# A state-space stage: delta x times B as TensorE products with diagonal matrices instead of a VectorE product

## The edit

Delta x is now made by GpSimd in SBUF (`dx`), turned by TensorE (piece F) and copied by ScalarE to `dxT`, with 64 tokens of one sequence on each half of the partitions. B is turned as well (piece R), and VectorE multiplies it, once a group, with an identity, so that `diag` holds for each pair of sequences and each state a diagonal matrix of B. In each unit TensorE multiplies `dxT` by `diag`: eight products of 64 rows and 128 columns, four on each half of the array, into `pbx`, which has two buffers in PSUM now. VectorE only scans. The order of the columns changes to sequence, state, time; the identity products read `h` with a stride. Two spreads (the new products of a unit) and the sums are staggered: unit u issues the spread of u + 1 and the sum of u - 2. B's rows no longer go through the DMA that copies to all partitions; C's rows are stored by four DMAs a group. `h` has 5 buffers instead of 6, and the tables of the pieces are new.

```diff
-    HB, DB = 6, 4
+    HB, DB = 5, 4
-        bcb = sb("bcb", [P, 2, NST, GT])
+        ccb = sb("ccb", [P, NQ, CQ * GT])
-        pdx = ps("pdx", [P, 2, GT])
-        pbx = ps("pbx", [P, CQ, GT])
+        dx = sb("dx", [P, GT])
+        dxT = sb("dxT", [P, 2, NB // 2, P])
+        id2 = sb("id2", [P, S])
+        diag = sb("diag", [P, 2, NB // 2, NST, S])
+        pbx = ps("pbx", [P, 2, CQ * GT])
...
-        PE_AT = {"Z": (32, 33, 34, 35), "T": (4, 7), "O": (69, 70, 72, 73), "X": (10, 11, 13, 15), "V": (12, 14, 16, 18),
-                 "B": (22,), "D": (25, 28, 29, 30)}
+        PE_AT = {"T": (4, 6), "X": (8, 9, 11, 13), "V": (10, 12, 14, 16), "B": (20,), "R": (22,), "D": (23, 26, 28, 30),
+                 "F": (29, 36, 44, 52), "Z": (15, 27, 31, 35), "O": (69, 70, 72, 73)}
...
+                    elif name == "F":
+                        k = NCH * g + r
+                        pe.wait_ge(sem("dx"), k + 1)
+                        s = pe_takes(pe, name, g, r)
+                        for b in range(NB // 2):
+                            mm = pe.transpose(psw[:, s, P * b:P * (b + 1)], dx[:, P * b:P * b + P], ident[:, :])
...
+                def spread(u):
+
+                    g, k, nq = u // NU, u // NQ, u % NQ
+                    taken(pe, "F", g, k % NCH)
+                    taken(pe, "R", g, 0)
+                    if u >= 2:
+                        pe.wait_ge(sem("scan"), u - 1)
+                    for b in range(NB // 2):
+                        for r in range(2):
+                            half, lo = slice(S * r, S * r + S), GT * r + P * b
+                            mm = pe.matmul(pbx[:, u % 2, lo:lo + P], dxT[half, k % 2, b, :], diag[half, g % 2, b, CQ * nq:CQ * nq + CQ, :].rearrange("p n l -> p (n l)"),
+                                           start=True, stop=True)
+                    mm.then_inc(sem("bx"), 1)
...
-                        mm = pe.matmul(psy[:, k % 2, :], ident[:, :], h[:, u % HB, j, :], start=(nq == 0 and j == 0),
+                        mm = pe.matmul(psy[:, k % 2, :], ident[:, :], h[:, u % HB, :, j, :], start=(nq == 0 and j == 0),
...
+                spread(0)
                 for g in range(NG):
                     for i in range(NU):
+                        u = NU * g + i
+                        if u + 1 < NU * NG:
+                            spread(u + 1)
+                        if u >= 2:
+                            summed(u - 2)
                         for n, q, r in due(PE_AT, g, i):
                             piece(n, q, r)
-                        summed(g, i)
+                for u in range(NU * NG - 2, NU * NG):
+                    summed(u)
...
+                def inputs(g, c):
+                    k = NCH * g + c
+                    q.wait_ge(sem("delta"), k + 1)
+                    q.wait_ge(sem("silu"), g + 1)
+                    if k:
+                        reader_takes(q, "F", (k - 1) // NCH, (k - 1) % NCH)
+                    q.tensor_tensor(paired(dx[:, :]), halves(delta[:, c, :]), halves(xc[:, g % 2, c, :]), ALU.mult).then_inc(sem("dx"), 1)
...
-                    v.tensor_tensor(pbx[:, :, :], bc(pdx[:, (NCH * g + c) % 2, None, :], [P, CQ, GT]), bcb[:, 0, CQ * nq:CQ * nq + CQ],
-                                    ALU.mult).then_inc(sem("bx"), 1)
                     v.wait_ge(sem("bx"), u + 1)
                     v.wait_ge(sem("dA"), u + 1)
                     if u >= HB:
                         v.wait_ge(sem("h_free"), u - HB + 1)
-                    v.tensor_tensor_scan(h[:, u % HB].rearrange("p j n -> p (j n)"), dA[:, u % DB].rearrange("p j n -> p (j n)"),
-                                         pbx[:, :, :].rearrange("p j n -> p (j n)"), 0.0, ALU.mult, ALU.add).then_inc(sem("scan"), 1)
+                    v.tensor_tensor_scan(h[:, u % HB].rearrange("p b j l -> p (b j l)"), dA[:, u % DB].rearrange("p b j l -> p (b j l)"),
+                                         pbx[:, u % 2, :], 0.0, ALU.mult, ALU.add).then_inc(sem("scan"), 1)
...
+                def spread(g, b):
+
+                    s = reader_takes(v, "R", g, 0)
+                    v.wait_ge(sem("id2"), 1)
+                    ins = v.tensor_tensor(diag[:, g % 2, b], bc(id2[:, None, :], [P, NST, S]),
+                                          bc(psw[:, s, 2 * NST * b:2 * NST * b + NST, None], [P, NST, S]), ALU.mult)
```

More of the change, by code:

```diff
@@ L692, in stage_mamba @@
         xnT = sb("xnT", [P, KD, GT])
-        xcp = sb("xcp", [P, NCH, NB, LP])
+        xcp = sb("xcp", [P, 2, NB, LP])
         xc = sb("xc", [P, 2, NCH, GT])
@@ L698, in stage_mamba @@
         dbc = sb("dbc", [DTR + 2 * NST, GT])
-        bcb = sb("bcb", [P, 2, NST, GT])
-        dA = sb("dA", [P, DB, CQ, GT])
-        h = sb("h", [P, HB, CQ, GT])
+        ccb = sb("ccb", [P, NQ, CQ * GT])
+        dA = sb("dA", [P, DB, NB, CQ, S])
+        h = sb("h", [P, HB, NB, CQ, S])
         yz = sb("yz", [P, NCH, GT])
-        pdx = ps("pdx", [P, 2, GT])
-        pbx = ps("pbx", [P, CQ, GT])
+        dx = sb("dx", [P, GT])
[3 more added lines that the diff above has]
+        pbx = ps("pbx", [P, 2, CQ * GT])
         psy = ps("psy", [P, 2, GT])
@@ L712, in stage_mamba, with halves, paired @@
         rows = d["bc_rows"]
-        PE_AT = {"Z": (32, 33, 34, 35), "T": (4, 7), "O": (69, 70, 72, 73), "X": (10, 11, 13, 15), "V": (12, 14, 16, 18),
-                 "B": (22,), "D": (25, 28, 29, 30)}
[L720 to L724, removed]
+        PE_AT = {"T": (4, 6), "X": (8, 9, 11, 13), "V": (10, 12, 14, 16), "B": (20,), "R": (22,), "D": (23, 26, 28, 30),
+                 "F": (29, 36, 44, 52), "Z": (15, 27, 31, 35), "O": (69, 70, 72, 73)}
+        ACT_AT = {"N": (4, 4, 8, 8), "T": (8, 10), "X": (12, 13, 15, 17), "V": (14, 16, 18, 20), "S": (21,), "B": (24,),
+                  "D": (27, 30, 32, 34), "L": (27, 35), "F": (33, 40, 48, 56), "Z": (19, 31, 35, 39), "G": (40,)}
+        POOL_AT = {"A": (26, 34, 35, 36), "M": (26, 35, 42, 50)}
+        DVE_AT = {"R": (23, 23, 24, 24), "O": (70, 71, 73, 74)}
+        YZ = 3
+        def halves(x):
+            return x.rearrange("p (r b l) -> p r b l", r=2, l=S)
+        def paired(x):
+            return x.rearrange("p (b r l) -> p r b l", r=2, l=S)
         def due(table, g, i):
@@ L766, in _ @@
                 for g in range(NG):
-                    sp.wait_ge(sem("rows_stored"), 16 * (g + 1))
+                    sp.wait_ge(sem("rows_stored"), 32 * CQ * (g + 1))
                     for nq in range(NQ):
@@ L770, in _ @@
                             sp.wait_ge(sem("hc"), NU * g - NQ + nq + 1)
[L771 to L774, removed]
+                        sp.dma_start(ccb[:, nq, :], rows[g:g + 1, nq, :].rearrange("o t -> (o t)").partition_broadcast(P)).then_inc(sem("bcast", nq), 16)
             @block.tensor
@@ L797, in piece @@
                         for k in range(KC):
-                            mm = pe.matmul(psw[:, s, :], cdiag[:, r, k, :], xcp[:, r, :, k:k + S], start=(k == 0), stop=(k == KC - 1))
+                            mm = pe.matmul(psw[:, s, :], cdiag[:, r, k, :], xcp[:, r % 2, :, k:k + S], start=(k == 0), stop=(k == KC - 1))
                     elif name == "B":
@@ L807, in piece @@
                         mm = pe.matmul(psw[:, s, :], wdt[:, r * P:(r + 1) * P], dbc[0:DTR, :], start=True, stop=True)
+                    elif name == "R":
+                        taken(pe, "B", g, 0)
+                        s = pe_takes(pe, name, g, r)
+                        for b in range(NB // 2):
+                            mm = pe.transpose(psw[:, s, 2 * NST * b:2 * NST * (b + 1)], dbc[DTR:DTR + 2 * NST, P * b:P * b + P], ident[DTR:DTR + 2 * NST, DTR:DTR + 2 * NST])
+                    elif name == "F":
+                        k = NCH * g + r
+                        pe.wait_ge(sem("dx"), k + 1)
+                        s = pe_takes(pe, name, g, r)
+                        for b in range(NB // 2):
+                            mm = pe.transpose(psw[:, s, P * b:P * (b + 1)], dx[:, P * b:P * b + P], ident[:, :])
                     elif name == "O":
@@ L813, in piece, with summed @@
                     mm.then_inc(sem("psw_ready", s), 1)
-                def summed(g, i):
-                    u, c, nq = NU * g + i, i // NQ, i % NQ
+                def spread(u):
[4 more added lines that the diff above has]
+                        pe.wait_ge(sem("scan"), u - 1)
+                    for b in range(NB // 2):
+                        for r in range(2):
[3 more added lines that the diff above has]
+                    mm.then_inc(sem("bx"), 1)
+                def summed(u):
+                    g, i = u // NU, u % NU
+                    c, nq = i // NQ, i % NQ
                     k = NCH * g + c
@@ L860, in piece @@
                         s = reader_takes(a, name, g, r)
-                        a.activation(xcp[:, r, :, KC - 1:LP], psw[:, s, :].rearrange("p (b l) -> p b l", b=NB), ACT.Copy
+                        if g or r >= 2:
```

(71 more changed lines are left out.)

## The computation

```python
delta, Bm, Cm = split(xc @ W_x.T)            # 64, 16 and 16 columns
delta = softplus(delta @ W_dt.T + b_dt)
deltaA = exp(delta[..., None] * A)
BX = delta[..., None] * Bm[:, :, None, :] * xc[..., None]
h[t] = deltaA[t] * h[t - 1] + BX[t]          # along each sequence, for each channel and state
y = einsum('bldn,bln->bld', h, Cm) + Dp * xc
out = y * silu(z) @ W_out.T
```

## Baseline

| | value |
|---|---|
| time, median of 3 runs | 2619.0 us (2614.22 to 2621.61) |
| the profiled execution, its own time | 2629.02 us |
| span of its trace | 2627.4 us |
| first and last scan of the stage | 385.3 and 881.5 us |
| from 382 to 892 us (510 us), VectorE busy | 483.7 us |
| the same stretch, TensorE busy | 400.5 us |
| the same stretch, GpSimd busy | 321.2 us |
| the same stretch, ScalarE busy | 290.8 us |
| GpSimd's product with C, one unit | 2.357 us |
| granted TensorE clock from 382 to 892 us | 0.94 to 0.97 |

### Its profile

The page is one execution under the profiler, slowest core; times in us unless marked ns, Lnnn a source line. Parts: engine busy times, 40 slices in busy tenths (PEclk is TensorE's granted clock), DMA queues, the critical chain, the costliest instruction groups (busy, mean ns, idle before and its releaser), DMA issues. The chain is left out here.

```text
span 2627.4 us, 39898 instructions
## 1 busy us (share of the span) xinstructions
PE 1977.3 (75%) x11402; PEld 1365.3 (52%) x11403; DVE 1627.7 (62%) x3531; ACT 984.1 (37%) x2859; POOL 1184.1 (45%) x983
## 2 busy tenths in 40 slices
PE   5699968787886648988868999788636799997310
PEld 5378723242432337666436888567521678776100
DVE  6599639999999684222764777555579333332633
ACT  1477546757573211332015777423310222222000
POOL 1488416656565302555003555355300444453674
PEclk9699979999999856898968999899855899999655
DMA  7700031303030104665331101000040788899332
GB/s 217 260 16 16 4 118 41 129 0 129 0 129 0 43 12 146 193 200 150 113 97 37 34 30 34 27 1 1 29 144 0 222 279 277 269 261 218 100 115 82
DMA packets 163241, 274.28 MB, mean 104 GB/s; under 512 B 28658, under 2 KB 95195, under 8 KB 162916
## 3 DMA queue, kind: packets, MB, share of 16 engines
q1 hardware_dynamic: 108644, 186.21, 22.3%
q0 software_dynamic: 24320, 58.81, 8.6%
q10 hardware_dynamic: 30144, 27.62, 3.1%
HBM read 222.94 MB, written 56.90 MB: 107 GB/s over the span
## 5 line engine op out<-in xcount | busy, mean ns | idle before, releaser
L954 POOL TENSOR_TENSOR b_h<-b_h,b_bcb 128x1024 f32<-128x1024 f32 x128 | 301.7, 2357 | 183.0 <-DVE b_h L996 182.1
L1350 POOL DMA_INDIRECT m1x_xb<-scratch_xn,m_tok x192 | 181.5, 945 | 357.0 <-issue 282.9
L822 PE MATMUL b_psy<-b_h,ident 128*128 128x512 f32 x512 | 262.2, 639 | 101.9 <-POOL b_h L954 101.7
L996 DVE TENSOR_TENSOR_SCAN b_h<-b_dA,b_pbx 128x1024 f32<-128x1024 f32 x128 | 292.6, 2286 | 4.4
L822 PEld LDWEIGHTS b_psy<-b_h,ident 128*128 128x128 f32 x512 | 92.8, 196 | 256.1 <-POOL b_h L954 151.4
L1448 DVE TENSOR_TENSOR m1x_hT<-m1x_sg,m1x_psh 128x128 f32<-128x128 f32 x192 | 55.2, 288 | 268.3 <-issue 135.0
L1388 PE MATMUL m1x_psh<-m1x_xe,m1x_w 128*128 128x128 f32 x1536 | 208.8, 280 | 14.3 <-DMA m1x_w<-in_m_w 11.7
L1413 ACT ACTIVATE m1x_xe<-m1x_psx 128x256 f32<-128x256 f32 x192 | 73.6, 383 | 384.1 <-DVE m1x_yb L1458 249.3
L923 ACT ACTIVATE b_dA<-b_delta,b_A 128x504 f32<-128x504 f32 x256 | 167.5, 706 | 109.3 <-DVE b_h L996 100.9
L1388 PEld LDWEIGHTS m1x_psh<-m1x_xe,m1x_w 128*128 128x128 f32 x1536 | 189.0, 194 | 20.7 <-issue 13.4
L1709 POOL TENSOR_TENSOR x_s<-x_s,x_rs 128x1024 f32<-128x1024 f32 x64 | 121.2, 1893 | 134.0 <-DVE x_rs L1876 133.9
(11 more groups left out here) (414 smaller groups left out, 4589.4 us busy)
## 6 DMA issues: line engine op xcount, KB each, us to landing
m1x_w<-in_m_w SPq DMA_DIRECT2D x192, 256.0 KB
b_bcb<-scratch_bc_rows SPq DMA_DIRECT2D x64, 512.0 KB, 4.8
scratch_y<-m1x_yb ACTq DMA_DIRECT2D x192, 128.0 KB
m0x_w<-in_m_w SPq DMA_DIRECT2D x64, 368.0 KB
scratch_y<-a_clear SPq DMA_DIRECT2D x16, 768.0 KB
m0c_yg<-scratch_y SPq DMA_DIRECT2D x16, 768.0 KB, 4.6
a_c<-in_ctxT SPq DMA_DIRECT2D x16, 512.0 KB, 3.4
m0x_w<-in_m_w SPq DMA_DIRECT2D x64, 128.0 KB
```

The costliest lines, as they stand in the source:

```text
L822: mm = pe.matmul(psy[:, k % 2, :], ident[:, :], h[:, u % HB, j, :], start=(nq == 0 and j == 0), stop=(nq == NQ - 1 and j == CQ - 1))
L954: q.tensor_tensor(hs, hs, bcb[:, 1, CQ * nq:CQ * nq + CQ], ALU.mult).then_inc(sem("hc"), 1)
L996: v.tensor_tensor_scan(h[:, u % HB].rearrange("p j n -> p (j n)"), dA[:, u % DB].rearrange("p j n -> p (j n)"), pbx[:, :, :].rearrange("p ...
L1350: g.indirect_dma_start(out=xb[:, j, :], out_offset=None, in_=xn, in_offset=bass.IndirectOffsetOnAxis(ap=tok[:, b:b + 1], axis=0)).then_inc ...
```

## Forecast, written ahead of the run

TensorE was to bound the loop: 94 us of units and 44 us of other work a group, 511 us over four groups after deductions, plus 3 us of start: 514 against 504 us, so 2630 us, range 2588 to 2690 us.

## Measured

The kernel now needs 1.7% more time.

The kernel became slower: 2668.93 us (median of 9 runs, 2660.25 to 2672.39) against 2624.55 us (10 runs, 2614.22 to 2631.91), a ratio of 1.0166 with a 95% interval of 1.0146 to 1.0185. The profiled execution took 2666.31 us, its span is 2664.6 us.

A forecast was written before the change was run, and what follows sets the result against it.

The forecast's parts named there:

- VectorE and GpSimd would no longer set the pace: In the loop: VectorE needs some 2.3 us a unit plus small work, GpSimd stays at 2.36 us, TensorE sets the pace.
- the two halves run beside each other: TensorE's eight new products take 0.86 us a unit; one after the other, 110 us more, chance one in ten.
- going to the halves and back costs 0.36 us a unit: On TensorE, in each unit: moving between the full array and strips adds 0.36 us, read from an earlier trace.
- Its two parts: TensorE's switching: 1.10 us to the next start instead of 0.86 before the strips, and 0.97 instead of 0.85 on them.
- The rival that the switch hides behind running products: In TensorE's loop: switching between full array and halves costs nothing, 46 us less, about 2585 us; no separate chance given.
- The sum of the loop: TensorE's four groups: 552 us, less 34 us run before the loop and 7 us behind it, 511 us.
- 2.94: TensorE's time per unit in us: identity products 1.72, new products on two halves 0.86, switching 0.36.
- The estimate of 44 us a group for the other pieces: TensorE's other work in a group of 32 units, with the new turns: 44 us.
- The longer start: Before the loop: product, turn, copy and first spread add some 3 us.

## Review

### Why the prediction had the direction and the limit right, and the size too small

The main cause: the change takes 1.23 us a unit from VectorE, which set the pace, and gives TensorE, which was busy for 398 of the loop's 504 us already, 1.28 us a unit more. With the change TensorE needs 3.00 us for a unit of spread and sums and is busy for 140.96 us of a stretch of 143; a group of 32 units takes 142.8 us instead of 126.7. Three runs moved only TensorE's products and the time followed: with four products of 128 columns on the whole array in place of the eight on halves (half of the outputs left out, the columns' time the same) a group took 132.7 us and the kernel 2628.59 us, with eight of 64 columns on the whole array 159.1 and 2735.07, with all eight on one half 169.4 and 2775.80 (one run of each of these two). Against 142.8 and 2668.93 that is 4.0 us of the kernel for each us of a group, with four groups.

Point by point:

- That VectorE and GpSimd would no longer set the pace: right in the main. VectorE waits 158.8 us for the new products, and the sums never wait for GpSimd. One exception was not foreseen: the diagonal matrices. VectorE makes four of them a group, of 1.21 us each, ahead of two scans, and TensorE then waits for a buffer, 2.0 us in each of the last three groups. With 2.6 us on the first two scans of the loop and 0.4 us near its end, TensorE waits 9.1 us for scans in all.
- That the two halves run beside each other: right. The prediction read it from products on four strips in another stage. With all products on one half the spread took 0.89 us longer, where 0.86 were expected.
- That going to the halves and back costs 0.36 us a unit: nearly right, and in part by luck. With the halves taken away a unit fell from 3.00 to 2.61 us, so 0.39 us, and the kernel from 2668.93 to 2628.59 us, level with the kernel before. Each way takes about half of it: on the way in, 0.52 us pass from the last record of the sums to the spread instead of 0.43, and some 0.2 between the spread's first two pairs of records instead of 0.11; on the way back, 0.53 between the first two records of the sums instead of 0.43. The prediction read its price where products of a single row, and not of the whole array, follow on the strips. Its two parts (0.24 ahead of the strips, 0.12 at their start) both belong to the way in, and the way back wasn't in it; a dearer way in made up for that. The rival that the switch hides behind running products is out. The Trainium skill, page "TensorEngine Tiling (Array Packing)", section "Tiling Modes", says that changing the tiling mode drains TensorE, while tiles of one mode run independently; the trace agrees with both, with 0.39 us for the pair of changes, and 16 records in 1.09 us on two halves against 1.98 on one.
- The sum of the loop, 511 us from the first spread to the last sum: too small, and the first step that failed. It measured 530 us, from 399.8 to 930.1. A unit is 3.00 us and not 2.94 (0.06 x 128 = 8 us), and TensorE's waits for scans (9 us, 6 of them behind the diagonal matrices) had no term at all. The estimate of 44 us a group for the other pieces nearly held: 44.8 us in the group from 675 to 818 us, from start to next start without the waits, which makes up the rest.
- The longer start, some 3 us: the second step that failed. The first scan came 16.2 us later. The first input product came 2.7 us later, which isn't the change's doing: the last products of the stage before this one, which the change leaves alone, already started at 326.06 us instead of 322.85. The other 13.5 us are the chain from there to the first scan, 56.2 us instead of 42.7. The trace shows three things in it: TensorE's wait behind the diagonal matrices for 3.81 us, three Z pieces that the new table puts ahead of the first spread, two of them mostly at half clock (granted 0.57 and 0.62 of 2.4 GHz, behind waits of TensorE of 3.81 and 2.02 us; they took 3.41 and 3.06 us for what takes 1.88 at full clock), and the copy of the turned delta x behind ScalarE's first exponentials. With two of the Z pieces and a third that ran still earlier put behind the first spread, and the copy ahead of the exponentials, the first scan came 9.1 us earlier, 8.1 of them behind the first input product, but the kernel gained 2.7 us only, as the Z pieces then ran in the full loop. The wait of 3.81 us stayed in that run and wasn't tested by itself.
- The prediction started from a median of 2619.0 us; with more runs it is 2624.55 us, which accounts for 5.5 us of the 39 between 2630 and 2669.

So the forecast of 11 us more, with a range of 2588 to 2690 us, stands against 44 us measured: against the forecast, the loop adds 19 us and the start some 10. What was mis-sized is a loop that ran at the limit of one engine, where each wait and each switch counts in full.

### What to carry to other kernels

Before work moves from the engine that sets the pace to another, add up that other engine's whole loop, pieces included, and not its share for the moved work alone: 1.23 us taken from VectorE were paid with 1.28 us on an engine that had a fifth of its time free. Small products on strips of the array do overlap, but each visit between whole-array products costs a switch there and back (0.39 us here), so it should pay to collect them into few visits, which no run here tried. And once an engine is full, a start that comes earlier because its work was moved into the loop gives back little (9.1 us earlier, 2.7 us gained).

### What the runs showed of the hardware that was not expected

On the whole array, f32 records with their own weights came no closer than 0.108 us in these runs: sixteen of 64 columns took 1.73 us, eight of 128 columns 0.89 us, so halving the columns saved nothing. The Trainium skill, page "TensorE: Matmul & The Clock Gate", section "LDWEIGHTS (loading the stationary operand)", gives a weight load a time of its columns over 1.2 in ns, by which an estimate for 128 columns is 107 ns; the 0.108 us of the records whose products had 64 columns and whose weights had 128 agrees. On the two halves of the changed kernel the pairs of load and product came closer, 16 in 1.09 us, and in the self-attention stage of the kernel before, on four strips of 32 rows, 32 of them started within 0.85 us.

The clock: in the loop before, TensorE idled between units and the granted clock of the stretch shown was 0.96 of 2.4 GHz; with the engine busy throughout it was 1.00. That gain is part of the times above and didn't outweigh the added work.
